# The states of a pair of heads in four products over both heads' columns in place of eight with the heads apart

## The chip, the cores and the metric

The kernel runs on one core of one Trainium2 chip, as one launch. The metric is the device time of that launch in microseconds (us); lower is better. Three runs of the kernel before took 1297.08, 1298.88 and 1294.29 us, a median of 1297.08.

## The reference, cut to what matters

The program is two layers of a small model on 4 sequences of 512 tokens with 256 channels. The part that the change touches is the first layer's mixer, a state-space scan with 32 heads of 8 channels and 64 states each. In chunks of tokens, every head sums its tokens' inputs into a state:

```python
decay_to_end = jnp.exp(cum[:, :, -1:, :] - cum)
S = jnp.einsum('bcqh,bcqhn,bcqhp->bchnp', decay_to_end, Br, xr)
...
_, Hprev = jax.lax.scan(step, h0, (jnp.moveaxis(A_chunk, 1, 0), jnp.moveaxis(S, 1, 0)))
...
y_inter = jnp.einsum('bcqh,bcqhn,bchnp->bcqhp', jnp.exp(cum), Cr, Hprev)
```

Here b is the sequence, c the chunk, q the token in the chunk, h the head, n one of 64 states and p one of 8 channels. The kernel uses chunks of 64 tokens, so a sequence has 8 chunks. After the mixer come a gated MLP, eight experts, a second mixer and eight more experts; none of these is touched.

## The kernel before, in words

All engines walk one list of pieces, `ORDER`, each taking the pieces that concern it, and they meet at semaphores. The mixer's heads are worked on in pairs: 16 pairs for each of 4 sequences, 64 units u in all, and four pairs make a quad. In one step of the list TensorE (PE) does this:

- `proj` for unit u (helper `product`, L353): the projections B and C of the pair, 2 x 2 products of 512 columns. ScalarE (ACT, L629) copies each out with the first tap of a convolution, and VectorE (DVE, L842) adds three more taps to each.
- `mix` for unit u-2 (L443 to L455): the states. It waits for `btok_read`.
- `dots` for unit u-1 (L421 to L437): 16 products of 64x64 for the scores within a chunk, which wait for the DVE's taps. After a wait for `state_read` (L439), four transposes (L441) turn the pair's B into tokens by states, in PSUM bank 6. ACT copies that to `btok` (L739).

At quad ends there follow `intra` (L466) and `inter` (L479), products into strips of 32 output partitions, and at sequence ends the gating and `join`.

The states live in bank 6 too. `btok` holds, for a tile t of 128 tokens, 128 columns: 64 states of the first head, then 64 of the second. `x_dec` (written by GpSimd, POOL, at L1161) holds the tokens' inputs times their decay, with the axes (tile and pair, r, h, c): r says which 64-token chunk of the tile, with the other chunk's tokens zero, h is the head and c its 8 channels. Each product has `btok` as the stationary operand and `x_dec` as the moving one. Before, head h's product takes the 64 columns of `btok` of that head and the 16 columns (r, c) of `x_dec` of that head, and writes 64 partitions of bank 6. That is 4 tiles x 2 heads = 8 products, each with half the array's columns. Then ACT (L745) copies the 128x64 result to `sums`, of which DVE's scan (L934) makes the running states, and counts `state_read` up by one.

A float32 product shows as two records (a weight load and a matmul each) in the trace: the 512 products of L453 are 1024 matmul records.

Of the kernel before, what the change touches and what calls it, by code (L numbers as in the profile page):

```python
# [11 lines left out]
ACT = mybir.ActivationFunctionType  # L12

P = 128
N_SEQ, SEQ, D = 4, 512, 256
TILES = SEQ // P
KD = D // P
HEADS, STATE, HDIM = 32, 64, 8
PAIRS = HEADS // 2
# [13 lines left out]
CHUNKS = SEQ // CHUNK  # L33
# [85 lines left out]
def build(nc, dram, out):  # L119
    with ExitStack() as ctx:  # L120
# [11 lines left out]
        banks = [ctx.enter_context(nc.psum_tensor(f"bank{i}", [P, 512], F32)) for i in range(4)]  # L132
# [53 lines left out]
        x_dec = [carve(4 * TILES * 2 * PW).rearrange("p (n r h c) -> p n r h c", r=2, h=2, c=HDIM) for _ in range(2)]  # L186
# [3 lines left out]
        btok = [carve(SEQ) for _ in range(2)]  # L190
        sums = [carve(QS) for _ in range(2)]
# [158 lines left out]
        def tensor(e):  # L350
# [5 lines left out]
            for piece in ORDER:  # L356
                kind, g = piece[0], piece[-1]
                if kind in ("turn0", "turn"):
# [4 lines left out]
                    if piece == ("turn", "m", 0):  # L363

                        e.wait_ge(dots_read, N_SEQ * PAIRS)
                        e.wait_ge(state_read, N_SEQ * PAIRS)
                        e.wait_ge(comb_done, N_SEQ * QUADS)
                    for k in range(KD):
                        psum, sig = take_bank(e, (*piece, k))
                        for t in range(TILES):  # L370
                            ins = e.transpose(psum[:, t * P:(t + 1) * P],  # L371
                                              normed_of(norm)[:, t, k * P:(k + 1) * P], ident)
                        ins.then_inc(sig, 1)
                elif kind == "zx":
# [5 lines left out]
                    for t in range(TILES):  # L380
                        ins = product(psum, [(hT[:, k, t * P:(t + 1) * P], w_in0[:, k, COL_DT:N_IN])
                                             for k in range(KD)], slice(t * HEADS, (t + 1) * HEADS))
# [8 lines left out]
                elif kind == "soft":  # L391
                    xT = x_mem[g % 2].rearrange("p (k n) -> p k n", k=KD)
                    wait_read(e, "x", g, KD - 1)
                    for half in range(2):
                        psum, sig = take_bank(e, ("xtok", g, half))
                        for t in range(2):
                            for k in range(KD):
                                ins = e.transpose(psum[:, (t * KD + k) * P:(t * KD + k + 1) * P],
                                                  xT[:, k, (2 * half + t) * P:(2 * half + t + 1) * P], ident)
                        ins.then_inc(sig, 1)  # L400
                elif kind == "sums":
# [5 lines left out]
                    for r in range(2):  # L407
                        ins = e.matmul(psum[:, (2 + r) * P:(3 + r) * P], const("parity")[:, r:r + 1].to_broadcast([P, P]),
                                       a, start=True, stop=True)
# [3 lines left out]
                elif kind == "proj":  # L413
                    u, m, hT = g, g % PAIRS, hT0[g // PAIRS % 2]
# [6 lines left out]
                elif kind == "dots":  # L421


                    u = g
# [5 lines left out]
                    for c in range(TILES):  # L430
                        for r in range(2):
                            cols = slice(c * P + r * CHUNK, c * P + (r + 1) * CHUNK)
                            for h in range(2):
                                part = slice(h * STATE, (h + 1) * STATE)
                                ins = e.matmul(dots_mem[r * CHUNK:(r + 1) * CHUNK, h, c * CHUNK:(c + 1) * CHUNK],  # L435
                                               BT[part, cols], CT[part, cols], start=True, stop=True)
                    ins.then_inc(dots_done, 1)  # L437
                    if u >= 1:
                        e.wait_ge(state_read, u)  # L439
                    for c in range(TILES):  # L440
                        ins = e.transpose(banks[6][:, c * P:(c + 1) * P], BT[:, c * P:(c + 1) * P], ident)  # L441
                    ins.then_inc(btok_done, 1)
                elif kind == "mix":  # L443

                    u, quad, q = g, g // 4, g % 4
                    if q == 0:
                        e.wait_ge(quad_done, 5 * (quad + 1))
                    e.wait_ge(btok_read, u + 1)
                    into = banks[6][:, 0:HDIM * CHUNKS].rearrange("p (c t r) -> p t r c", t=TILES, r=2)
                    for t in range(TILES):  # L450
                        for h in range(2):
                            part = slice(h * STATE, (h + 1) * STATE)
                            ins = e.matmul(into[part, t, :, :], btok[u % 2][:, t * P + h * STATE:t * P + (h + 1) * STATE],  # L453
                                           x_dec[quad % 2][:, t * 4 + q, :, h, :], start=True, stop=True)
                    ins.then_inc(state_done, 1)  # L455
                elif kind == "intra":

                    quad = g
# [3 lines left out]
                    for h in range(2):  # L462
                        for t in range(TILES):
                            for q in range(4):
                                E = decay[(4 * quad + q) % 8].rearrange("p (h t i) -> p h t i", h=2, t=TILES)
                                ins = e.matmul(banks[7][32 * q:32 * q + 2 * PW, t * CHUNK:(t + 1) * CHUNK],  # L466
                                               x_padded[quad % 2][:, t * 4 + q, 3 * h * HDIM:(3 * h + 4) * HDIM],
                                               E[:, h, t, :], start=(h == 0 and t == 0), stop=(h == 1),
                                               skip_group_check=True)
                    ins.then_inc(intra_done, 1)  # L470
                elif kind == "inter":
                    quad = g
                    e.wait_ge(scanned, 2 * (quad + 1))
                    for t in range(TILES):
                        for r in range(2):
                            c = 2 * t + r
                            for q in range(4 if c else 0):
                                at = (1 - r) * 2 * QS + q * CHUNKS + c - 1
# [3 lines left out]
                                               start=False, stop=(r == 1), skip_group_check=True)  # L482
# [46 lines left out]
                elif kind == "expert0":  # L529
# [9 lines left out]
                    if ex > 0:  # L539
# [4 lines left out]
                        for half in range(2):  # L544
                            psum, sig = take_bank(e, ("proj0", g, ex - 1, half))
                            for i in range(2):
                                t = 2 * half + i
# [27 lines left out]
                elif kind == "out1":  # L575
# [3 lines left out]
                    for half in range(2):  # L579
                        psum, sig = take_bank(e, ("N", g, half), 6 + half)  # L580
                        for i in range(2):
                            t = 2 * half + i
# [41 lines left out]
        def scalar(e):  # L624
# [8 lines left out]
            for piece in ORDER:  # L633
# [106 lines left out]
                elif kind == "mix":  # L740
                    u, quad, q = g, g // 4, g % 4
                    if quad >= 2 and q == 0:
                        e.wait_ge(scanned, 2 * (quad - 1))
                    e.wait_ge(state_done, u + 1)
                    e.activation(sums[quad % 2].rearrange("p (x q c) -> p x q c", x=HDIM, q=4)[:, :, q, :],  # L745
                                 banks[6][:, 0:HDIM * CHUNKS].rearrange("p (x c) -> p x c", x=HDIM),
                                 ACT.Copy).then_inc(state_read, 1)
                elif kind == "inter":
                    quad = g
                    e.wait_ge(rows_in[quad % 2], 16 * (quad // 2 + 1))  # L750
# [79 lines left out]
        def vector(e):  # L830
# [43 lines left out]
            for piece in ORDER:  # L874
# [48 lines left out]
                elif kind == "intra":  # L923

                    quad = g
                    if quad == 0:
                        e.wait_ge(cleared, 4)
                    e.wait_ge(state_read, 4 * (quad + 1))
                    e.wait_ge(quad_done, 5 * (quad + 1))
                    if quad >= 1:  # L930
                        e.wait_ge(inter_done, quad)
# [427 lines left out]
```

## Time and profile before

| | |
|---|---|
| median of 3 runs | 1297.08 us |
| profiled execution, device time | 1297.8 us |
| its span, first to last instruction | 1296.0 us |
| PE, share of the span busy | 87% |
| DVE | 59% |
| ACT | 35% |
| POOL | 31% |
| mean granted TensorE clock | 0.917 |

The first mixer is the stretch from about 47 to 500 us; the change lies wholly in it. Shares of the whole span mix stages, so a stage is read by its own waits and by the chain of work that ended last. The profiled execution is 0.7 us above the median of the runs.

### The profile page before, as it was taken

To read this page: it belongs to the slowest core of one execution; us is meant where nothing else is said; L and a number is where in the kernel's file an instruction comes from. 1 tells how busy PE (TensorE), PEld (TensorE's weight loads), DVE (VectorE), ACT (ScalarE), POOL (GpSimd) and SP (SyncE) were. 2 spreads that over 40 slices of the span, in tenths; PEclk is the share of its full clock that TensorE was granted. 3 is DMA by queue.
4 is the path that set the end of the run, shared out by engine and by line. 5 is a ranking of instruction groups with operands and counts; after the bars stand their busy time and mean duration, and the time that the engine had idled before them with its cause. 6 is when DMAs were issued, how large, how long until landed. Compare 5 with 4: busy or idle time off the path is not lost.

```text
span 1296.0 us, 20685 instructions
## 1 busy us (share of the span) xinstructions
PE 1122.4 (87%) x8273; PEld 662.7 (51%) x8280; DVE 765.8 (59%) x1585; ACT 457.4 (35%) x789; POOL 398.2 (31%) x451
## 2 busy tenths in 40 slices
PE   4798998999899994999999999997897774947996
PEld 2455555555555553466556666555555422514342
DVE  1596798789868893232334343664647566664563
ACT  3445653644454442211211112451153271370220
POOL 1436155435516352010112433224414202202111
PEclk9899999999999996999999999998898796877676
DMA  7201111012102322100002200000000000000000
GB/s 265 71 27 42 45 47 54 26 53 75 43 6 81 107 59 85 59 1 1 1 0 64 47 1 1 1 1 1 1 0 1 1 0 0 17 1 0 17 17 16
DMA packets 33952, 43.10 MB, mean 33 GB/s; under 512 B 15168, under 2 KB 21568, under 8 KB 33216
## 3 DMA queue, kind: packets, MB, share of 16 engines
q1 hardware_dynamic: 33424, 40.21, 9.5%
q0 software_dynamic: 432, 1.57, 0.7%
q8 instruction: 65, 1.06, 0.3%
q14 instruction: 31, 0.25, 0.1%
HBM read 38.87 MB, written 2.36 MB: 32 GB/s over the span
## 4 chain that ended last, share of the span: by engine, by line
PE 60%; DVE 14%; issue 14%; POOL 5%; SPq 3%; ACT 3%; DMA 1%; POOLq 0%; DVEq 0%; ACTq 0%
PE bank L353 41%; PE dots_mem L353 13%; DVE area L842 4%; DVE rowB L842 2%; SPq L1252 2%; POOL area L1182 1%; PE dots_mem L435 1%; PE bank L441 1%; PE bank L453 1%; DVE stats L850 1%; POOL X L1192 1%; DVE wide L842 1%; SPq L1224 1%; PE bank L371 1%; POOL area L1136 1%
## 5 line engine op out<-in xcount | busy, mean ns | idle before, releaser
L353 PE MATMUL bank<-hT,w_in 128*128 128x512 f32 x708 | 328.8, 609 | 8.5 <-DVE rowB L842 7.6
L353 PEld LDWEIGHTS bank<-hT,w_in 128*128 128x128 f32 x708 | 132.4, 195 | 150.0 <-issue 136.4
L842 DVE SCALAR_TENSOR_TENSOR area<-bank,params,area 128x510 f32<-128x510 f32 (+2 forms) x219 | 160.9, 740 | 30.8 <-ACT area L629 30.6
L842 DVE SCALAR_TENSOR_TENSOR rowB<-bank,params,rowB 128x511 f32<-128x511 f32 (+2 forms) x192 | 142.1, 740 | 39.6 <-ACT rowB L629 39.3
L1136 POOL TENSOR_TENSOR area<-area,consts 128x512 f32<-128x512 f32 x64 | 83.3, 1301 | 180.3 <-DMA area<-cum_rows 180.3
L1126 POOL TENSOR_SCALAR stats<-stats 128x4 f32<-128x4 f32 x40 | 8.4, 209 | 383.0 <-DVE stats L854 306.8
L1177 POOL TENSOR_TENSOR quad_mem<-quad_mem 128x512 f32<-128x512 f32 x64 | 68.8, 1085 | 128.5 <-ACT quad_mem L772 128.5
L353 PE MATMUL bank<-w_in,quad_mem 128*128 128x256 f32 x344 | 81.6, 389 | 6.5 <-POOL quad_mem L1177 3.5
L629 ACT ACTIVATE rowB<-bank,params 128x512 f32<-128x512 f32 x64 | 49.6, 776 | 101.2 <-PE bank L353 101.2
L629 ACT ACTIVATE area<-bank,params 128x512 f32<-128x512 f32 x73 | 56.7, 776 | 68.8 <-PE bank L353 68.8
L353 PEld LDWEIGHTS bank<-w_in,quad_mem 128*128 128x128 f32 x344 | 66.9, 196 | 25.2 <-issue 12.1
L1046 DVE SCALAR_TENSOR_TENSOR quad_mem<-bank,route,quad_mem 128x256 f32<-128x256 f32 x72 | 31.1, 477 | 78.5 <-PE bank L353 78.4
L1141 POOL TENSOR_TENSOR area<-area,smalls 128x512 f32<-128x512 f32 x64 | 68.7, 1074 | 5.0
L453 PEld LDWEIGHTS bank<-quad_mem 128*64 128x64 f32 x1024 | 35.7, 140 | 53.1 <-issue 44.0
L353 PE MATMUL bank<-y_mem,area 128*128 128x256 f32 x128 | 35.7, 447 | 30.0 <-POOL area L1182 30.0
L772 ACT ACTIVATE quad_mem<-bank 128x512 f32<-128x512 f32 x44 | 25.8, 594 | 91.1 <-PE bank L353 91.1
L353 PE MATMUL bank<-quad_mem,XN 128*128 128x512 bf16 x87 | 33.7, 517 | 27.2 <-DVE quad_mem L1099 26.8
L1192 POOL TENSOR_TENSOR X<-X,to_add 128x256 f32<-128x256 f32 x64 | 46.4, 748 | 35.2 <-DVE to_add L1003 35.2
L1182 POOL TENSOR_TENSOR area<-area 128x512 f32<-128x512 f32 x16 | 24.1, 1537 | 97.8 <-DVE area L1075 97.8
L441 PE MATMUL bank<-consts,rowB 128*128 128x128 f32 x256 | 43.4, 293 | 11.2 <-ACT quad_mem L745 11.1
L827 ACT ACTIVATE rowB<-bank 128x512 f32<-128x512 f32 x28 | 16.7, 597 | 94.7 <-PE bank L353 94.7
L353 PEld LDWEIGHTS bank<-y_mem,area 128*128 128x128 f32 x128 | 29.0, 230 | 37.7 <-POOL area L1182 21.8
(227 smaller groups left out, 1986.4 us busy)
## 6 DMA issues: line engine op xcount, KB each, us to landing
area<-cum_rows SPq DMA_DIRECT2D x128, 128.0 KB, 3.0
w_in<-in_w_in SPq DMA_DIRECT2D x9, 512.0 KB, 7.5
X<-in_x SPq DMA_DIRECT2D x4, 512.0 KB, 10.9
quad_mem<-cum_rows SPq DMA_DIRECT2D x16, 128.0 KB, 3.4
y_mem<-quad_mem SPq DMA_DIRECT2D x128, 16.0 KB, 1.9
w_in<-in_w_fc SPq DMA_DIRECT2D x1, 2048.0 KB, 8.2
w_in<-in_w_proj SPq DMA_DIRECT2D x1, 2048.0 KB, 12.1
out_x<-X SPq DMA_DIRECT2D x4, 512.0 KB, 2.9
```

The lines of the kernel that those rows point to most:

```text
L353: ins = e.matmul(psum[:, cols], lhsT, rhs, start=(i == 0), stop=(i == len(pairs) - 1))
L441: ins = e.transpose(banks[6][:, c * P:(c + 1) * P], BT[:, c * P:(c + 1) * P], ident)
L453: ins = e.matmul(into[part, t, :, :], btok[u % 2][:, t * P + h * STATE:t * P + (h + 1) * STATE], x_dec[quad % 2][:, t * 4 + q, :, h, :], s ...
L629: e.activation(dst, psum[:, :], ACT.Identity, bias=b, scale=w).then_inc(conv_begun, 1)
L842: ins = e.scalar_tensor_tensor(out=dst[:, s:SEQ], in0=banks[b][:, 0:SEQ - s], scalar=w(TAPS - 1 - s), in1=dst[:, s:SEQ], op0=ALU.mult, op1 ...
L1046: ins = e.scalar_tensor_tensor(out=y[:, t, :], in0=src, scalar=wt, in1=y[:, t, :], op0=ALU.mult, op1=ALU.add)
L1136: e.tensor_tensor(E8, E8, const("future").unsqueeze(1).to_broadcast([P, 2 * TILES, CHUNK]), ALU.add).then_inc(masked, 1)
L1141: e.tensor_tensor(E, E, smalls[s % 2][:, 2, :, 2 * m:2 * m + 2].rearrange("p t h -> p h t").unsqueeze(3) .to_broadcast([P, 2, TILES, CHUNK ...
L1177: e.tensor_tensor(h[:, k, :], h[:, k, :], h[:, k, :], ALU.mult).then_inc(hidden_sq, 1)
L1182: e.tensor_tensor(sg[:, c, :], sg[:, c, :], xc[:, c, :], ALU.mult).then_inc(comb1, 1)
L1192: e.tensor_tensor(row, row, to_add[n % 2][:, :], ALU.add).then_inc(added, 1)
L1252: e.dma_start(y_bufs[s % 2][at:at + PW, Q // 2, :].rearrange("p (t r i) -> p r t i", r=2, i=CHUNK) [:, r], y_quad[quad % 2][32 * q + r * P ...
```

## The change

One product now takes all 128 columns of `btok` (both heads) and all 32 columns (r, h, c) of `x_dec`. It computes four blocks of which two are wanted: the first head's states by the first head's inputs (partitions 0 to 63, columns h = 0) and the second head's by the second's (partitions 64 to 127, h = 1). The two cross blocks are written to bank 6 and never read. So four products are left of eight, twice as wide in both operands. The two wanted blocks lie in different columns, so ACT copies them with two instructions of 64 partitions x 64 columns, each counting `state_read`; every wait for it counts to twice as much.

```diff
-                        e.wait_ge(state_read, u)
+                        e.wait_ge(state_read, 2 * u)
...
-                    into = banks[6][:, 0:HDIM * CHUNKS].rearrange("p (c t r) -> p t r c", t=TILES, r=2)
-                    for t in range(TILES):
-                        for h in range(2):
-                            part = slice(h * STATE, (h + 1) * STATE)
-                            ins = e.matmul(into[part, t, :, :], btok[u % 2][:, t * P + h * STATE:t * P + (h + 1) * STATE],
-                                           x_dec[quad % 2][:, t * 4 + q, :, h, :], start=True, stop=True)
+
+                    into = banks[6][:, 0:2 * HDIM * CHUNKS].rearrange("p (h c t r) -> p t r h c", h=2, t=TILES, r=2)
+                    for t in range(TILES):
+                        ins = e.matmul(into[:, t, :, :, :], btok[u % 2][:, t * P:(t + 1) * P],
+                                       x_dec[quad % 2][:, t * 4 + q, :, :, :], start=True, stop=True)
                     ins.then_inc(state_done, 1)
...
-                    e.activation(sums[quad % 2].rearrange("p (x q c) -> p x q c", x=HDIM, q=4)[:, :, q, :],
-                                 banks[6][:, 0:HDIM * CHUNKS].rearrange("p (x c) -> p x c", x=HDIM),
-                                 ACT.Copy).then_inc(state_read, 1)
+                    for h in range(2):
+                        rows, at = slice(h * STATE, (h + 1) * STATE), h * HDIM * CHUNKS
+                        e.activation(sums[quad % 2].rearrange("p (x q c) -> p x q c", x=HDIM, q=4)[rows, :, q, :],
+                                     banks[6][rows, at:at + HDIM * CHUNKS].rearrange("p (x c) -> p x c", x=HDIM),
+                                     ACT.Copy).then_inc(state_read, 1)
...
-                    e.wait_ge(state_read, 4 * (quad + 1))
+                    e.wait_ge(state_read, 8 * (quad + 1))
```

On PE, in the step of a unit in the first quad, before (rows are line, operation, output and operands, moving shape of the output, and how many in a row):

```order
L353 MATMUL bank<-hT,w_in 128x512 x4
L453 MATMUL bank<-quad_mem 64x2x8 x8
L435 MATMUL dots_mem<-area,rowB 64x64 x16
L441 MATMUL bank<-consts,rowB 128x128 x4
L466 MATMUL bank<-area,quad_mem 32x64 x32
```

and with the change (its lines below L450 stand one higher):

```order
L353 MATMUL bank<-hT,w_in 128x512 x4
L452 MATMUL bank<-quad_mem 128x2x16 x4
L435 MATMUL dots_mem<-area,rowB 64x64 x16
L441 MATMUL bank<-consts,rowB 128x128 x4
L465 MATMUL bank<-area,quad_mem 32x64 x32
```

Nothing has moved: eight products over 64 partitions and 2x8 columns have become four over 128 partitions and 2x16 columns, in the same place.

On ACT, in one such step, before (with the semaphores that each waits for):

```order
L629 ACTIVATE rowB<-bank,params 128x512 [waits bank3_written,btok_done]
L629 ACTIVATE area<-bank,params 128x512 [waits bank0_written,inter_done]
L745 ACTIVATE quad_mem<-bank 128x8x8 [waits state_done]
L735 ACTIVATE area<-area 128x512 [waits masked]
L739 ACTIVATE quad_mem<-bank 128x512 [waits btok_done,state_done]
```

and with the change:

```order
L628 ACTIVATE rowB<-bank,params 128x512 [waits bank3_written,btok_done]
L628 ACTIVATE area<-bank,params 128x512 [waits bank0_written,inter_done]
L746 ACTIVATE quad_mem<-bank 64x8x8 [waits state_done]
L746 ACTIVATE quad_mem<-bank 64x8x8
L734 ACTIVATE area<-area 128x512 [waits masked]
L738 ACTIVATE quad_mem<-bank 128x512 [waits btok_done,state_done]
```

The copy of the states has become two copies in a row, the second without a wait, ahead of the exponential (L735 before, L734 now) and of the copy of `btok`. VectorE, GpSimd and the DMA queue issue what they issued before.

## Rows read from the trace of the kernel before

**Rows 1.** Stretches: us; busy us (x) of PE, PEld, DVE, ACT, POOL; PEclk; DMA share; GB/s.

```profile
272.00:385.00 113.00, 105.00 (x1398) 62.21 (x1396) 90.41 (x151) 56.70 (x111) 53.67 (x58) 0.98 0.16 48
...
301.18:306.40 5.22, 5.22 (x62) 2.93 (x61) 4.25 (x8) 2.79 (x5) 4.87 (x7) 1.00 0.00 0
496.57:499.37 2.80, 2.80 (x80) 2.63 (x80) 1.37 (x2) 0.22 (x1) 0.00 (x0) 0.50 0.08 18
```

**Rows 2.** Timeline of PE, one unit: start us, us, line, operation, out<-in, shape, records.

```profile
301.18 0.64 PE L453 MATMUL bank<-quad_mem 128*64 128x16 f32 x16
301.75 0.69 PE L435 MATMUL dots_mem<-area,rowB 64*64 64x64 f32 x32
302.38 0.66 PE L441 MATMUL bank<-consts,rowB 128*128 128x128 f32 x4
302.87 3.60 PE L353 MATMUL bank<-hT,w_in 128*128 128x512 f32 x8
```

**Rows 3.** The chain of work that ended last, 47 to 505 us: shares by line.

```profile
by line: PE bank L353 33.2%; issue 18.7%; DVE area L842 7.4%; DVE rowB L842 5.7%; SPq L1252 4.9%; PE dots_mem L435 3.9%; PE bank L441 3.8%; PE bank L453 3.6%; DVE wide L842 2.2%; SPq L1224 2.2%; POOL area L1136 2.0%; PE bank L479 1.7%; DMA
```

**Rows 4.** Waits of PE, 47 to 505 us: us in total, times, longest.

```profile
PE bank L441 <- ACT quad_mem L745: 11.1, 4, 3.4
PE bank L353 <- DVE rowB L842: 7.6, 9, 1.5
```

**Rows 5.** Timeline of PE: full-width weights under few moving columns.

```profile
355.70 1.97 PE L353 MATMUL bank<-w_in,hT 128*128 128x32 f32 x16
357.51 10.55 PE L353 MATMUL bank<-hT,w_in 128*128 128x512 f32 x24
...
367.98 0.64 PE L453 MATMUL bank<-quad_mem 128*64 128x16 f32 x16
...
695.79 1.85 PE L353 MATMUL bank<-w_router,hT 128*128 128x8 f32 x16
```

**Rows 6.** Groups by line and shape: records, busy us, mean ns, idle before.

```profile
L453 PE MATMUL bank<-quad_mem 128*64 128x16 f32 x1024 | 42.0, 213 | 5.5 <-POOL quad_mem L1163 4.8 <-ACT quad_mem L739 0.7
```

**Rows 7.** Timeline of PE: the transposes, followed by products into narrow strips.

```profile
312.82 0.66 PE L441 MATMUL bank<-consts,rowB 128*128 128x128 f32 x4
313.41 1.10 PE L466 MATMUL bank<-area,quad_mem 128*32 128x64 f32 x64
```

**Rows 8.** Timeline of ACT and PE around the copy of the states.

```profile
302.02 0.21 ACT L745 ACTIVATE quad_mem<-bank 128x64 f32<-128x64 f32 x1
302.12 0.63 ACT L735 ACTIVATE area<-area 128x512 f32<-128x512 f32 x1
...
339.22 0.22 ACT L745 ACTIVATE quad_mem<-bank 128x64 f32<-128x64 f32 x1
...
339.49 0.66 PE L441 MATMUL bank<-consts,rowB 128*128 128x128 f32 x4 [3.42 <-ACT quad_mem L745]
...
490.93 0.65 PE L453 MATMUL bank<-quad_mem 128*64 128x16 f32 x16
...
491.62 0.22 ACT L745 ACTIVATE quad_mem<-bank 128x64 f32<-128x64 f32 x1 [0.61 <-PE bank L453]
```

**Rows 9.** Timeline of PE: states at the ends of two stretches, and waits.

```profile
56.96 0.99 PE L453 MATMUL bank<-quad_mem 128*64 128x16 f32 x16 [4.77 <-POOL quad_mem L1163]
...
383.19 0.65 PE L453 MATMUL bank<-quad_mem 128*64 128x16 f32 x16
...
437.16 0.65 PE L453 MATMUL bank<-quad_mem 128*64 128x16 f32 x16
...
440.85 3.72 PE L353 MATMUL bank<-w_out,y_mem 128*128 128x256 f32 x16 [0.84 <-POOL y_mem L1171]
...
471.26 0.65 PE L453 MATMUL bank<-quad_mem 128*64 128x16 f32 x16
...
481.71 0.65 PE L453 MATMUL bank<-quad_mem 128*64 128x16 f32 x16
...
496.57 1.04 PE L453 MATMUL bank<-quad_mem 128*64 128x16 f32 x16 [0.75 <-ACT quad_mem L739]
```

More of the change, by code:

```diff
@@ L365, in tensor @@
                         e.wait_ge(dots_read, N_SEQ * PAIRS)
-                        e.wait_ge(state_read, N_SEQ * PAIRS)
+                        e.wait_ge(state_read, 2 * N_SEQ * PAIRS)
                         e.wait_ge(comb_done, N_SEQ * QUADS)
```

## The prediction

> **What bounds the kernel now.** I read four views: the stretches, the timeline of TensorE (PE) over one unit, the waits, and the chain of work that ended last.
>
> In the first mixer PE is busy for 105.00 of 113.00 us, with DVE second at 90.41 and ACT at 56.70 [rows 1]. One quiet unit, from one unit's states to the next's, takes 5.22 us, and PE has no gap in it [rows 1]: states at 301.18, scores at 301.75, transposes at 302.38, the next projections at 302.87, and the next states at 306.40 [rows 2]. So a unit without a neighbour's trouble costs what PE's pieces cost, and the states are 0.57 of 5.22 us.
>
> That does not hold for all 64 units. The chain gives the states (L453) 3.6% of the 458 us from 47 to 505 [rows 3]: 16.5 us, at 0.57 each some 28 units. Around the sequence ends the chain runs over DVE's taps instead, and PE waits there: four times, 11.1 us in all, for ACT's copy of the states, which stands behind work that DVE is late with, and nine times, 7.6 us, for DVE to free a bank [rows 4]. A mix that grows just ahead of such a wait only shortens it.
>
> **The change on PE.** Two records per product: 16 records of 64 weight columns and 16 moving columns become 8 records of 128 and 32.
>
> Before, the group lasts 0.64 us and one record 0.213 [rows 2, 6], so records start (0.64 - 0.21)/15 = 0.029 us apart. From the last start to the scores remain 0.57 - 15 x 0.029 = 0.135 us.
>
> The new shape stands elsewhere in the trace: the step-size projection has 128x128 float32 weights under 32 moving columns. Its 16 records take from 355.70 to 357.51, which is 0.113 us each [rows 5]. With 8 moving columns, in a router, 16 records take 1.85 us with the last one's end, so at most 0.116 each [rows 5]. Four times fewer columns hardly help, so the full-width weights set this time, not the columns streamed. I take 0.113: 8 x 0.113 = 0.90 us.
>
> The Trainium skill ("TensorE: Matmul & The Clock Gate", LDWEIGHTS) has a weight load cost its columns divided by 1.2 GHz, 107 ns for 128 and 53 for 64. By that the states would take 16 x 53 = 8 x 107 = 0.85 us before and after, and the change would be worth nothing. The trace agrees for 128 columns (0.113) and not for 64 (0.029, about half of 0.053). Another page ("TensorEngine Tiling (Array Packing)", Key Properties) speaks against the change: different tiles load weights and multiply in parallel. Before, the two heads sit in two column tiles; after, there is one full-width tile. No row shows a 64-column tile alone.
>
> The borders change too. Transposes to full-width projections take 0.49 us (302.38 to 302.87) [rows 2], transposes to narrow strips 0.59 (312.82 to 313.41) [rows 7]: going from full width to tiles costs 0.10. Such a border now stands behind the states, and goes from ahead of them. What it costs there: 8 projection records to the states take 3.53 us (302.87 to 306.40) [rows 1, 2], 24 take 10.47 (357.51 to 367.98) [rows 5], so 16 take 6.94, one 0.434, eight 3.47, and the border 0.06.
>
> Per unit: 0.90 + 0.10 - 0.06 - 0.57 = **+0.37 us**. If instead only the old tail of 0.135 follows the last record, with 0.014 for 16 more columns (0.434/512 each), it is 7 x 0.113 + 0.149 - 0.06 - 0.57 = **+0.31**. The first takes its border from other successors, the second from another width; both are equally near, and I take +0.34.
>
> **The change on ACT.** A second copy of 64 partitions by 64 elements: as many elements per partition as now, so 0.21 us, and it can start 0.10 behind the first, as the exponential does now (302.02, 302.12) [rows 8]. PE waits for both before the transposes. New timing from the start of the states: last record at 7 x 0.113 = 0.79, ending about 0.28 later (the length of a record in the step-size group, 1.97 - 15 x 0.113 [rows 5]); ACT reacts 0.04 after the end, as at 490.93 + 0.65 = 491.58 against 491.62 [rows 8], so the first copy starts at 1.11, the second at 1.21 and ends at 1.42; PE goes on 0.05 after such an end (339.22 + 0.22 against 339.49 [rows 8]), at 1.47. PE itself arrives after the states (0.91 to 0.97) and the scores (302.38 - 301.75 = 0.63): 1.54 to 1.60. So the copy hides, by only 0.07 to 0.13 us. Where PE already waits for ACT (four times), it costs 0.10 each: +0.4 us. ACT's other work has room (56.70 of 113). DVE, POOL and the DMA queue issue the same; the bank's other readers see no new wait.
>
> **How many units pay.** The 28 on the chain do. From 383.19 to 437.16 lie ten states, and PE waits for no engine until 0.84 us at 440.85 [rows 9], though the chain is drawn over the DMA queue; 0.84 / 0.34 is 2.5, so I count 8 of the ten. From 471.26 to 481.71 are three more [rows 9] ahead of the last projections: 3. The last one, at 496.57, is followed by the final scan: 1. That is 40. The other 24 stand before PE's waits [rows 4] and are eaten by them. The first and the last states run at low granted clock, the last at 0.50 [rows 1], where the group takes 1.04 us, not 0.64 [rows 9]; I let their +0.34 double: +0.7.
>
> Sum: 40 x 0.34 = 13.6, + 0.4, + 0.7 = **+14.7 us**. On the profiled execution (device time 1297.8) that gives 1312.5; it stands 0.7 above the median 1297.08, so the forecast is **1312 us**.
>
> Bounds: below, only the chain's 28 at +0.31 and no extras, +8.7, 1305.8; above, all 64 at +0.37 and the extras, 23.7 + 1.1 = +24.8, 1321.9.
>
> **The rivals.**
>
> *A record costs a fixed time (faster).* If the wide record starts as soon after the last as the narrow one does, 0.029, the states take 7 x 0.029 + 0.149 = 0.35 us, and with the border gone the unit gains 0.57 + 0.06 - 0.35 = 0.28; 40 units give -11.2, or **1286**. It decides below 7x + 0.149 = 0.63, a record of 0.069 us. For it: 213 ns per record whatever is in it looks like a fixed cost, and 16 records become 8 [rows 6]. Against it: both full-width rows, 0.113 and at most 0.116 [rows 5]. The Trainium skill ("TensorEngine Tiling (Array Packing)", Instruction Overhead) has such a rule, about 60 cycles per matmul whatever its columns below that; the trace shows 0.029 and 0.113 for two widths. Chance 0.10.
>
> *Weights cost by the column (no change).* If 128 columns cost twice the 0.029 of 64, a record is 0.058, and a unit gains 0.63 - 7 x 0.058 - 0.149 = 0.08; 40 units give -3, **1294**. For it: the products do the same wanted work. Against it: the same two rows. Chance 0.05.
>
> *All units pay (slower still).* If the waits at the sequence ends are not eaten but pushed along, because DVE there is fed by the late projections, 64 x 0.34 + 1.1 = +22.9, **1320**. Against it: the longest wait is 3.4 us [rows 4], ten times what one unit adds. Chance 0.10.
>
> *The second copy becomes a wait.* If ACT reacts 0.2 us later than worked out, PE stands 0.1 us more per paying unit, +4, **1316**. Its point is the 0.07 to 0.13 us above. Chance 0.10.
>
> **How the numbers follow.** About 0.3%, 4 us, is what a measurement can tell. The forecast has 0.65; with the two slower rivals, slower has 0.85, faster 0.10, no change 0.05. From 1304 to 1322 the range holds the forecast's bounds, rounded down a little for the few units that DVE might hide more, and both slower rivals.
>
> **What would show it.** In the changed profile: 512 matmul records of 128 columns at L452, starting 0.11 us apart; 0.91 to 0.97 us from the states' start to the scores; a quiet unit of 5.53 to 5.59 us in place of 5.22; 128 copies of 0.21 us at L746; the four waits for ACT (11.1 us in all) shorter by up to 0.6 each, none new for ACT in quiet units. It is wrong if the states take 0.57 us or less, or if quiet units grow and the whole does not.

## The result, and the profile after

The changed kernel takes **1309.58 us** (median of 4 runs, 1308.06 to 1310.00) against 1296.96 (4 runs of the kernel before, beside it): a ratio of 1.0097, interval 1.0077 to 1.0116, or 12.6 us more. The forecast was 1312, in a range from 1304 to 1322. The profiled execution of the changed kernel took 1308.06 us, its span 1306.3; of it PE is busy 87%, DVE 59%, ACT 37%, POOL 31%.

The timeline of PE over one quiet unit of the changed kernel, with the next states as its end; it answers to [rows 2]:

```profile
71.23 0.97 PE L452 MATMUL bank<-quad_mem 128*128 128x32 f32 x8
72.14 0.69 PE L435 MATMUL dots_mem<-area,rowB 64*64 64x64 f32 x32
72.77 0.66 PE L441 MATMUL bank<-consts,rowB 128*128 128x128 f32 x4
73.26 3.60 PE L353 MATMUL bank<-hT,w_in 128*128 128x512 f32 x8
76.69 0.97 PE L452 MATMUL bank<-quad_mem 128*128 128x32 f32 x8
```

The unit takes 76.69 - 71.23 = 5.46 us, where it took 5.22. From the states to the scores pass 0.91 us instead of 0.57: +0.34. From the projections to the next states pass 3.43 instead of 3.53: -0.10. Scores and transposes take what they took. PE has no gap in the unit, as before. That is **+0.24 us per quiet unit**.

Inside the group, the same timeline over short stretches, from the group's start to just behind its first, second, third and fourth record, and from 71.60 to its end:

```profile
71.23 0.19 PE L452 MATMUL bank<-quad_mem 128*128 128x32 f32 x1
71.23 0.30 PE L452 MATMUL bank<-quad_mem 128*128 128x32 f32 x2
71.23 0.42 PE L452 MATMUL bank<-quad_mem 128*128 128x32 f32 x3
...
71.60 0.61 PE L452 MATMUL bank<-quad_mem 128*128 128x32 f32 x4
```

Each record from the second on ends about 0.11 us behind the one before it: 0.30 to 0.42, and the last four take 0.61 with the last one's own length. With eight records and starts from 71.23 to 71.93, the first gap is 0.03 and the other six are 0.111 each: 0.03 + 6 x 0.111 = 0.70. From the last start to the scores remain 0.21.

The groups by line and shape of the changed kernel, which answer to [rows 6] (records, busy us, mean ns, idle before):

```profile
L452 PE MATMUL bank<-quad_mem 128*128 128x32 f32 x512 | 64.0, 269 | 5.2 <-POOL quad_mem L1164 4.5 <-ACT quad_mem L738 0.7
L746 ACT ACTIVATE quad_mem<-bank 64x64 f32<-64x64 f32 x128 | 27.9, 218 | 9.4 <-PE bank L452 7.2
```

512 records instead of 1024, and 64.0 us busy instead of 42.0. The 128 copies are there, 0.22 us each.

The waits of PE from 47 to 515 us, against [rows 4]:

```profile
PE bank L441 <- ACT quad_mem L746: 9.5, 3, 3.2
PE bank L353 <- DVE rowB L843: 5.3, 6, 1.2
```

Three waits for ACT's copy in place of four, 1.6 us less in all; six for DVE in place of nine, 2.3 us less. Longer states ate into them, and nothing new stands beside them.

The chain of work that ended last, 47 to 515 us, shares by line, against [rows 3]:

```profile
by line: PE bank L353 40.5%; issue 18.2%; PE bank L452 6.1%; DVE area L843 5.7%; PE bank L441 5.2%; PE dots_mem L435 4.6%; DVE rowB L843 3.8%; PE bank L465 2.2%; DVE wide L843 2.2%; ACT area L628 2.1%; PE bank L478 2.1%; SPq L1253 2.1%; POO
```

The states hold 6.1% of 468 us, 28.5 us, where they held 16.5. PE's lines have grown and DVE's have shrunk: the chain now runs over PE in more places.

Unit by unit, the scores of the changed kernel start later than before by 0.32 us in the first unit, whose scores stand ahead of any changed product (the first states start at 57.00 against 56.96), by 2.41 in the third, 3.81 in the ninth, 5.93 in the 25th, 8.27 in the 41st and 11.16 in the 63rd; the last `inter` starts at 511.73 instead of 499.37, 12.4 us later. Behind it the program takes 794.6 us to its end against 796.6, work that the change does not touch, so the spans differ by only 10.3; in the nine other runs that leave this part alone it took from 796.1 to 799.3, so a difference of 2 us there is taken as scatter.

Two places are dearer than a quiet unit: the beginning and the end of the mixer, at low clock. The timeline of PE at the beginning, changed kernel:

```profile
57.00 1.58 PE L452 MATMUL bank<-quad_mem 128*128 128x32 f32 x8 [4.49 <-POOL quad_mem L1164]
58.51 1.13 PE L435 MATMUL dots_mem<-area,rowB 64*64 64x64 f32 x32
...
60.48 5.46 PE L353 MATMUL bank<-hT,w_in 128*128 128x512 f32 x8
```

and the same projections before, for comparison:

```profile
59.85 3.91 PE L353 MATMUL bank<-hT,w_in 128*128 128x512 f32 x8
```

The stretches of one microsecond around them, changed kernel (PE's granted clock is the third number from the end):

```profile
60.00:61.00 1.00, 1.00 (x5) 0.82 (x4) 0.47 (x1) 0.28 (x1) 0.92 (x2) 0.50 0.00 0
...
63.00:64.00 1.00, 1.00 (x3) 0.44 (x2) 0.00 (x0) 0.00 (x0) 1.00 (x2) 0.50 0.00 0
64.00:65.00 1.00, 1.00 (x4) 0.50 (x3) 0.00 (x0) 0.78 (x1) 1.00 (x2) 0.89 0.00 0
```

After the wait of 4.49 us the granted clock stays at 0.50 (1.2 GHz) until a little past 64 us, 7 us after PE went on; before, it had left that level at about 60.5, 3.5 us after PE went on at 56.96. So the projections behind the first states took 5.46 us instead of 3.91. That the wide states are what made the stay longer is not shown: in the run of the section on the full-width projections (e7), whose states are those of the kernel before, the same stay is long too.

```profile
54.00 1.04 PE L460 MATMUL bank<-quad_mem 128*64 128x16 f32 x16 [5.38 <-POOL quad_mem L1169]
...
56.94 4.97 PE L353 MATMUL bank<-hT,w_in 128*128 128x512 f32 x8
```

```profile
58.00:59.00 1.00, 1.00 (x2) 0.46 (x2) 0.00 (x0) 0.00 (x0) 1.00 (x2) 0.50 0.00 0
59.00:60.00 1.00, 1.00 (x2) 0.29 (x1) 0.00 (x0) 0.00 (x0) 0.92 (x2) 0.65 0.00 0
```

There the clock was at 0.50 until about 59.7, 5.7 us after PE went on, and the projections took 4.97 us. At the end of the mixer, changed kernel:

```profile
507.83 1.91 PE L452 MATMUL bank<-quad_mem 128*128 128x32 f32 x8 [0.75 <-ACT quad_mem L738]
509.68 1.94 PE L465 MATMUL bank<-area,quad_mem 128*32 128x64 f32 x64
```

The last states take 1.85 us to the next group, about 0.9 more than before.

### The profile page after: what moved, and what is told of

Read it like the earlier page. It is cut to its first block, busy times and chain, and to the rows that moved or that the text cites. A ratio compares the mean times of both kernels' runs of the same rounds, so it can differ in the third digit from the quotient of the medians.

```text
span 1306.3 us, 19732 instructions
## 1 busy us (share of the span) xinstructions
PE 1142.3 (87%) x7768; PEld 697.4 (53%) x7768; DVE 769.2 (59%) x1585; ACT 483.9 (37%) x853; POOL 398.8 (31%) x451
## 4 chain that ended last, share of the span: by engine, by line
PE 65%; issue 13%; DVE 11%; POOL 5%; ACT 3%; SPq 1%; DMA 1%; POOLq 0%; DVEq 0%; ACTq 0%
PE bank L353 44%; PE dots_mem L353 13%; DVE area L843 3%; PE bank L452 2%; PE bank L441 2%; PE dots_mem L435 2%; POOL area L1183 1%; DVE rowB L843 1%; DVE stats L851 1%; POOL X L1193 1%; PE bank L371 1%; ACT area L628 1%; PE bank L465 1%; DVE wide L843 1%; PE bank L478 1%
## 5 line engine op out<-in xcount | busy, mean ns | idle before, releaser
L1137 POOL TENSOR_TENSOR area<-area,consts 128x512 f32<-128x512 f32 x64 | 83.1, 1298 | 181.0 <-DMA area<-cum_rows 181.0
L452 PEld LDWEIGHTS bank<-quad_mem 128*128 128x128 f32 x512 | 68.3, 195 | 35.7 <-issue 28.9
L452 PE MATMUL bank<-quad_mem 128*128 128x32 f32 x512 | 64.0, 269 | 5.2 <-POOL quad_mem L1164 4.5
```

The lines of the kernel that those rows point to most:

```text
L452: ins = e.matmul(into[:, t, :, :, :], btok[u % 2][:, t * P:(t + 1) * P], x_dec[quad % 2][:, t * 4 + q, :, :, :], start=True, stop=True)
L1137: e.tensor_tensor(E8, E8, const("future").unsqueeze(1).to_broadcast([P, 2 * TILES, CHUNK]), ALU.add).then_inc(masked, 1)
```

## The experiments

The theory, A where an expectation uses letters: records of 64 weight columns were cheap because the two heads sat in different column tiles, and one tile loads its weights while the other multiplies; the change gave that up. Rivals for where the loss comes from: narrow weights are cheap by themselves; the moving columns, or the wider stride at which the bank is written; ACT's second copy; a longer stay at low clock. Each kernel is compared with runs of the kernel before on the same chip.

### The heads in turn (e1_heads_in_turn)

The kernel before, with the same eight products in another order: four of one head, then four of the other, so that the column tile changes once instead of at each product.

```diff
-                    for t in range(TILES):
-                        for h in range(2):
-                            part = slice(h * STATE, (h + 1) * STATE)
+                    for h in range(2):
+                        part = slice(h * STATE, (h + 1) * STATE)
+                        for t in range(TILES):
```

> The kernel before, its eight products per unit issued head by head (four of the first head, then four of the second) instead of head and head in turn. Theory A (two column tiles work beside each other, and the change gives that up): with one tile eight records long there is nothing to overlap, so records start 0.05 us or more apart instead of 0.029, the group takes 0.8 us or more instead of 0.64, a quiet unit 5.4 or more instead of 5.22, and the time is 1305 to 1312 us. Theory B (a narrow record is cheap and a full-width one dear whatever stands beside it): 0.029 apart, 5.22 per unit, 1297 us.

Measured: 1305.90 us against 1297.96, ratio 1.0063 (1.0042 to 1.0085). PE's timeline, and the group by line:

```profile
73.37 0.90 PE L453 MATMUL bank<-quad_mem 128*64 128x16 f32 x16
74.20 0.69 PE L435 MATMUL dots_mem<-area,rowB 64*64 64x64 f32 x32
...
L453 PE MATMUL bank<-quad_mem 128*64 128x16 f32 x1024 | 57.7, 212 | 6.3 <-POOL quad_mem L1163 5.6 <-ACT quad_mem L739 0.7
```

The group takes 0.90 us instead of 0.64 [rows 2], so records start on average (0.90 - 0.21)/15 = 0.046 us apart instead of 0.029. A quiet unit takes 5.47 us, +0.25: per quiet unit as much as the change costs, with the same work, the same copies and the same instructions. In the time it is about 8 us against 12.6, partly because the stretch from the first to the third states grew here only by two quiet units (12.47 us against 11.95 before; 14.23 in the changed kernel).

The mean of 0.046 hides two paces. The timeline from the group's start to growing distances behind it, heads in turn:

```profile
73.37 0.29 PE L453 MATMUL bank<-quad_mem 128*64 128x16 f32 x2
73.37 0.35 PE L453 MATMUL bank<-quad_mem 128*64 128x16 f32 x3
73.37 0.40 PE L453 MATMUL bank<-quad_mem 128*64 128x16 f32 x4
73.37 0.66 PE L453 MATMUL bank<-quad_mem 128*64 128x16 f32 x12
```

and the same before, heads alternating:

```profile
301.18 0.29 PE L453 MATMUL bank<-quad_mem 128*64 128x16 f32 x4
301.18 0.35 PE L453 MATMUL bank<-quad_mem 128*64 128x16 f32 x6
301.18 0.41 PE L453 MATMUL bank<-quad_mem 128*64 128x16 f32 x8
```

Every 0.058 us one record ends in the first kernel, and two, one of each head by their order, in the second. In the middle of the group e1 too is at the double pace (eight records in 0.26 us, where the heads overlap), and its last four are single again. So a 64-column record costs 0.058 us while one head works alone, about half of the 0.111 of a 128-column one, and 0.029 only where two heads run side by side. What the order of the heads gives is shown by this run, and it contradicts narrow weights being cheap by themselves. A head's column tile and the half of the bank that it writes go together in all these kernels, so no run tells the two apart. The Trainium skill ("TensorEngine Tiling (Array Packing)", Key Properties), by which different tiles load and multiply in parallel, agrees with this run. The rule of "TensorE: Matmul & The Clock Gate" (LDWEIGHTS) in the Trainium skill, 53 ns for a 64-column load, is near the 0.058 of one head alone and far from the 0.029 of alternating tiles.

### Sixteen moving columns (e4_sixteen_moving)

The changed kernel with full-width weights, but only the first head's 16 moving columns, which both copies then read. It leaves out the second head's wanted block, so the second head's states are taken from the wrong inputs.

```diff
-                        ins = e.matmul(into[:, t, :, :, :], btok[u % 2][:, t * P:(t + 1) * P],
-                                       x_dec[quad % 2][:, t * 4 + q, :, :, :], start=True, stop=True)
+                        ins = e.matmul(into[:, t, :, 0, :], btok[u % 2][:, t * P:(t + 1) * P],
+                                       x_dec[quad % 2][:, t * 4 + q, :, 0, :], start=True, stop=True)
...
-                        rows, at = slice(h * STATE, (h + 1) * STATE), h * HDIM * CHUNKS
+                        rows, at = slice(h * STATE, (h + 1) * STATE), 0
```

> The changed kernel with full-width weights but only the first head's 16 moving columns. It leaves out the second head's own inputs. If the full-width weights set the price of a record, records stay 0.09 to 0.10 us apart and the time is 1308 to 1310 us. If the doubled moving columns or their strided way into PSUM cost it, records fall to 0.05 or so, and the time to 1302 or less.

Measured: 1309.38 us, ratio 1.0084 (1.0055 to 1.0114).

```profile
75.32 0.96 PE L452 MATMUL bank<-quad_mem 128*128 128x16 f32 x8
76.21 0.69 PE L435 MATMUL dots_mem<-area,rowB 64*64 64x64 f32 x32
```

From states to scores pass 0.89 us, against 0.91 with 32 columns. Halving what streams gives back 0.02 us of 0.34: the weights' width sets the price, not the moving columns or the wider stride. The records start 0.111 us apart as with 32 columns, not the 0.09 to 0.10 that was expected; what is saved lies behind the last start.

### Narrow products with two copies (e2_two_copies)

The changed kernel's layout of the bank and its two copies, but the eight narrow products, heads alternating, as before.

```diff
-                        ins = e.matmul(into[:, t, :, :, :], btok[u % 2][:, t * P:(t + 1) * P],
-                                       x_dec[quad % 2][:, t * 4 + q, :, :, :], start=True, stop=True)
+                        for h in range(2):
+                            part = slice(h * STATE, (h + 1) * STATE)
+                            ins = e.matmul(into[part, t, :, h, :], btok[u % 2][:, t * P + h * STATE:t * P + (h + 1) * STATE],
+                                           x_dec[quad % 2][:, t * 4 + q, :, h, :], start=True, stop=True)
```

> The changed kernel with the eight narrow products of before, written into its new layout, so that of the change only the two copies on ACT are left. If the second copy hides as the prediction had it, 0.1 us at each of four waits: 1297 to 1298 us, and PE waits for ACT as before. If the second copy is a part of the loss: 1300 us or more, with new waits of PE for it in quiet units.

Measured: 1302.85 us (12 runs), ratio 1.0036 (1.0017 to 1.0055). PE's weight loads and ACT in one quiet unit:

```profile
75.43 0.44 ACT L748 ACTIVATE quad_mem<-bank 64x64 f32<-64x64 f32 x2
...
75.93 0.42 PEld L441 LDWEIGHTS bank<-consts,rowB 128*128 128x128 f32 x4 [0.15 <-ACT quad_mem L748]
```

Two copies take 0.44 us, so the second starts some 0.22 behind the first; the prediction had 0.10. Behind the short states PE waits for it: a quiet unit takes 5.31 us, +0.09, and from the 17th to the 23rd unit +0.14 to +0.15. So the second copy alone is a cost with the states as they were. As a measure of ACT's share in the changed kernel the run misses, since there the states end later for PE too; the next run is that measure.

### One copy (e3_one_copy)

The changed kernel with one copy of 128 partitions that counts `state_read` up by two. It takes the cross block for the second head, so that head's states are not the wanted ones.

```diff
-                    for h in range(2):
-                        rows, at = slice(h * STATE, (h + 1) * STATE), h * HDIM * CHUNKS
-                        e.activation(sums[quad % 2].rearrange("p (x q c) -> p x q c", x=HDIM, q=4)[rows, :, q, :],
-                                     banks[6][rows, at:at + HDIM * CHUNKS].rearrange("p (x c) -> p x c", x=HDIM),
-                                     ACT.Copy).then_inc(state_read, 1)
+                    e.activation(sums[quad % 2].rearrange("p (x q c) -> p x q c", x=HDIM, q=4)[:, :, q, :],
+                                 banks[6][:, 0:HDIM * CHUNKS].rearrange("p (x c) -> p x c", x=HDIM),
+                                 ACT.Copy).then_inc(state_read, 2)
```

> The changed kernel with one copy of 128 partitions on ACT instead of two of 64. It leaves out the second head's states: the copy takes the cross block for them. If the second copy hides: 1309 us, as the changed kernel, at most 1 less. If the copy is a part of the loss: 1306 or less.

Measured: 1308.27 us, ratio 1.0079 (1.0054 to 1.0104), which overlaps the changed kernel's. In its trace the quiet units still come 0.235 us later each, and from the third unit's scores to the 63rd's the delay grows by 8.69 us, against 8.75 with two copies. The second copy explains next to nothing of the loss. In the changed kernel it just fits:

```profile
72.25 0.46 ACT L746 ACTIVATE quad_mem<-bank 64x64 f32<-64x64 f32 x2
72.73 0.63 ACT L734 ACTIVATE area<-area 128x512 f32<-128x512 f32 x1
```

The copies end at 72.71, and PE goes on to the transposes at 72.77, which is 0.63 behind its scores: its own time.

### The states twice (e5_states_twice)

The kernel before with its eight products issued twice, to count the units that pay.

```diff
-                    for t in range(TILES):
+                    for t in [*range(TILES), *range(TILES)]:
```

> The kernel before with the eight narrow products of each unit issued twice, so that the states grow by 16 x 0.029 = 0.46 us in every unit and nothing else changes. If some 40 of 64 units pay and the waits at the sequence ends eat the rest: 40 x 0.46 = 18.6 us more, 1316 us. If all pay: 64 x 0.46 = 29.7, 1327 us. If only the 28 units on the drawn chain pay: 13, 1310 us.

Measured: 1315.70 us against 1299.99, ratio 1.0118 (1.0096 to 1.0141), 15.4 us.

```profile
75.58 1.11 PE L453 MATMUL bank<-quad_mem 128*64 128x16 f32 x32
```

16 more records cost 1.11 - 0.64 = 0.47 us, again 0.029 each, and a quiet unit takes 5.69. By the times, 15.4/0.47 = 33 units pay (27 to 39 by the interval); in the trace the delay grows by 17.41 us from the third unit's scores to the 63rd's, 37 units' worth. All 64 would be 30 us: ruled out.

### PE kept busy ahead of the first states (e6_kept_busy, e6b_kept_busy_again, e10_changed_again, e8_before_kept_busy)

The changed kernel, with work of no use in place of most of PE's wait ahead of the first states; e8 is the same edit on the kernel before, e10 the changed kernel itself once more.

```diff
+                    if u == 0:
+                        for _ in range(2):
+                            product(banks[7], [(w_in0[:, k, COL_B:COL_B + P], hT0[0][:, k, :]) for k in range(KD)])
```

> The changed kernel with two projections more (into an unused PSUM bank) in the wait ahead of the first states, so that PE does not stand still there. In the profiles with full-width states the granted clock stays at 0.50 some 3 us longer after that wait than in the kernel before, and the second unit's scores come 2 us later. If that is a part of the loss, and it is due to the standstill: the second unit is 2 us earlier, and the time 1307 to 1308 us. If it is chance: 1309 to 1310 us, as the changed kernel.

Measured: 1305.92 us against 1299.99, ratio 1.0047 (1.0029 to 1.0065). In its trace the second unit's projections run in 3.60 us, at full clock, and the scores behind them come 2.9 us earlier than in the changed kernel's. That looked like a loss of some 6 us to low clock. So it was run again, beside the changed kernel itself:

> The changed kernel once more, beside the two that follow. If its loss is 0.97% of the kernel before: 12 to 13 us above it. If the loss of the first comparison was partly chance: 8 us or less.

> The changed kernel with two projections more in the wait ahead of the first states, once more. If the longer stay at the low granted clock is a part of the loss, it is 2 to 6 us below the changed kernel of the same comparison; if not, within 1 us of it.

> The kernel before with the same two projections in the same wait. Its states are narrow, and its granted clock was low for 3.6 us there. If the narrow states suffer less from the low clock: 0 to 1.5 us below the kernel before, so that the two kernels differ less when both are kept busy (10 to 11 us). If both gain alike: the difference stays 12 to 13 us.

Measured, all against 1297.98: the changed kernel again 1308.58, ratio 1.0077 (1.0059 to 1.0095); kept busy, 1308.44, ratio 1.0079 (1.0066 to 1.0092); the kernel before kept busy, 1296.77, ratio 0.9989 (0.9978 to 1.0000). Side by side the filler gains the changed kernel nothing in the times. The first run and its repetition contradict each other there. The repeated changed kernel itself came at 10 us, between what the two theories had said of it, and the two kernels kept busy differ by 11.7 us, again between what the expectation of e8 had for either theory.

The traces say more. The stretch from the first to the third states (PE's busy time comes behind the length, its granted clock is the third number from the end): before, changed, changed and kept busy (e6b), before and kept busy (e8), and e7, which has the states of before and no filler.

```profile
56.96:68.91 11.95, 11.95 (x120) 7.14 (x120) 6.56 (x11) 4.90 (x9) 11.64 (x13) 0.86 0.09 32
57.00:71.23 14.23, 14.23 (x104) 8.99 (x105) 6.70 (x11) 5.67 (x11) 13.84 (x15) 0.76 0.09 31
57.33:68.35 11.02, 11.02 (x104) 6.98 (x105) 6.70 (x11) 5.67 (x11) 10.71 (x11) 1.00 0.10 34
55.42:65.87 10.45, 10.45 (x121) 5.87 (x121) 6.50 (x11) 4.90 (x9) 10.14 (x10) 1.00 0.13 44
54.00:67.06 13.06, 13.06 (x120) 7.58 (x120) 6.56 (x11) 4.90 (x9) 12.75 (x14) 0.78 0.09 32
```

PE has no gap in any of them. With the filler the clock is at 1.00 throughout, and the changed kernel takes 3.2 us less (2.9 against the repeat without filler, 13.95), the kernel before 1.5 less. In e7 the low clock costs 2.6 with narrow states: how much it costs differs from kernel to kernel, and the width alone doesn't say it. From the first states to the last `inter` pass 452.8 and 451.7 us with the filler, 454.7 and 456.0 without. Behind that the executions scatter by up to 3.6 us (794.6 to 798.2), which can hide such a gain. What the low clock costs of the whole time lies between nothing (side by side) and some 4 us (1.0077 less 1.0047 of 1298), and these runs don't settle it.

### The full-width projections by halves (e7_projections_by_halves, e9_halves_kept_busy)

If alternating column tiles are what made the states cheap, products that stand full-width elsewhere should gain by being split. The kernel before, untouched in its states; the step-size projection and both routers [rows 5] go in two halves of 64 weight columns that alternate. e9 is the same with the filler of e6.

```diff
+            def by_halves(psum, hT, t, w, cols):
+                for k in range(KD):
+                    for half in range(2):
+                        rows = slice(half * 64, (half + 1) * 64)
+                        ins = e.matmul(psum[rows, cols], hT[:, k, t * P + half * 64:t * P + (half + 1) * 64], w[:, k, :],
+                                       start=(k == 0), stop=(k == KD - 1), skip_group_check=True)
+                return ins
...
-                        ins = product(psum, [(hT[:, k, t * P:(t + 1) * P], w_in0[:, k, COL_DT:N_IN])
-                                             for k in range(KD)], slice(t * HEADS, (t + 1) * HEADS))
+                        ins = by_halves(psum, hT, t, w_in0[:, :, COL_DT:N_IN], slice(t * HEADS, (t + 1) * HEADS))
...
-                        ins = product(psum, [(hT[:, k, t * P:(t + 1) * P], w[:, k, :]) for k in range(KD)],
-                                      slice(t * EXPERTS, (t + 1) * EXPERTS))
+                        ins = by_halves(psum, hT, t, w, slice(t * EXPERTS, (t + 1) * EXPERTS))
```

> The kernel before, with the change turned round elsewhere: the step-size projection and the two routers, which have full-width weights under 32 or 8 moving columns, split into two 64-column halves that alternate. If two tiles side by side make narrow records cheap: 16 records of 0.113 become 32 of 0.03 to 0.036, plus a border of 0.1 to 0.2 us, 0.5 to 0.7 us less at each of 12 places, and 1290 to 1294 us if most of them are on the path. If twice the records cost as much or more: 1297 us or above.

Measured: **1286.34 us** against 1299.99, ratio 0.9904 (0.9884 to 0.9925): faster than both kernels.

```profile
116.48 1.13 PE L360 MATMUL bank<-w_in,hT 128*64 128x32 f32 x32
117.53 7.99 PE L353 MATMUL bank<-hT,w_in 128*128 128x512 f32 x18
...
691.39 1.11 PE L360 MATMUL bank<-w_router,hT 128*64 128x8 f32 x32
```

The step-size projection takes 1.05 us to the next group where it took 1.81, a router 1.11 with its last record where it took 1.85 [rows 5], with twice the records. To the next group, ten of the four step-size and eight router groups save 0.67 to 0.77 each, one router 1.18 and the first group of all, at low clock, 1.59. The first, and the same one before:

```profile
17.72 1.92 PE L360 MATMUL bank<-w_in,hT 128*64 128x32 f32 x32 [0.78 <-ACT hT L666]
```

```profile
17.72 3.62 PE L353 MATMUL bank<-w_in,hT 128*128 128x32 f32 x16 [0.78 <-ACT hT L660]
```

That is 9.9 us in all; the measured gain is 12.5 (9.8 to 15.1), and where the rest lies was not traced.

> The kernel before with the step-size projection and the routers in alternating halves, and two projections more in the wait ahead of the first states. If the two gains add: 12 to 14 us below the kernel before, 1284 to 1287 us. If the first sequence's wait eats the second: 12 us below.

Measured: 1284.66 against 1297.98, ratio 0.9902 (0.9889 to 0.9915), which overlaps the run without the filler: no gain from it is shown in the times here either.

## Why the prediction was right, and where its terms were off

**What bounds the stage: right.** A quiet unit is PE's pieces end to end, and its growth is that of the states and their borders.

**Eight records at 0.113: right in price, one too many.** The records start 0.111 us apart, but the first pair only 0.03: 0.70 us to the last start instead of 0.79. A full price per record was charged for the first as well, which comes ready loaded from under the projection's tail. The end of the group, 0.21 to the scores, is between the two tails of the working (0.113 + 0.10, and 0.149), at its upper end. States to scores took 0.91. The 0.91 to 0.97 named for it is not what the working gives, which is 0.94 (7 x 0.113 + 0.149) to 1.00 (0.90 + 0.10); 0.91 has the border ahead taken off (0.57 + 0.34), which lies before the states. That the measured time meets its lower end is luck: the working is too long by 0.03 to 0.09, mainly the first gap.

**The border ahead: mis-sized.** It was put at -0.06 and is -0.10, the same size as [rows 7] gave for transposes to strips. With the states this makes +0.24 per unit where +0.34 was taken, below the lower of the two workings, +0.31; the quiet unit is 5.46, not 5.53 to 5.59.

**The units that pay: right.** From the third unit's scores to the 63rd's the delay grows by 11.16 - 2.41 = 8.75 us, 36 units at 0.24, where 40 were counted; in the trace of the repeated changed kernel (e10) it grows by 10.61, 44 units; doubled states give 33 by the times and 37 by the trace. The waits at sequence ends shrank, as said, and the rival in which all units pay is out. So the main term is about 9 to 11 us where 13.6 was written.

**ACT's second copy: right that it hides, for a reason that was off.** It was put 0.10 behind the first, as the exponential stands behind the copy [rows 8], and starts about 0.24 behind it. The first copy in turn came sooner, 1.02 us after the states' start (71.23 to 72.25) and not 1.11, so the second ends at 1.48 where 1.42 was worked out, and PE arrives at 1.54: the slack of 0.07 to 0.13 is 0.01, with the 0.05 that PE takes to go on. It would have cost 0.09 to 0.15 per unit behind the short states (e2), and costs about nothing behind the long ones (e3). The waits for ACT show no extra 0.1.

**Low clock: mis-sized in the profiled execution.** +0.7 was allowed. In the trace the first two units lose 2.41 us, of which two quiet units explain 0.5, and the last states lose 0.9: together about 2.8. At half clock the last states take 1.85 us where 0.91 is their time at full clock; that the projections behind the first ones would run at that clock for more than 3 us longer was in no term, and it can come with narrow states too (e7). So the 14.7 of the prediction came out near 12.4 at the last `inter`, with a main term too large and this one too small: that the forecast is off by only 2.4 us of 12.6 rests in part on these two errors offsetting each other, which is luck. How much of the low clock stays in the medians is open (e6, e6b).

**The rivals.** The fixed price per record is out: 269 ns is the mean record, 0.111 the distance. So is the price by the column as it was counted, by which a 128-column record would be 0.058, twice 0.029. Its idea was near, its number not: one head alone pays 0.058 for 64 columns (e1) and the full width 0.111, but the 0.029 was two heads side by side, and that is what the change gave up.

## What to carry to other kernels

Merging two narrow products into one wide one is no saving where float32 weights set the pace: 16 records in two alternating column tiles took 0.57 us, 8 of full width 0.91. Where a full-width product streams few columns, try the opposite, two 64-column halves that alternate, which here took 1% off the whole kernel. Before such an edit look at the distance of starts within the group rather than at the mean length of a record, and at the widths of the groups on both sides.

## What the runs showed that was not expected

- The order of the same eight narrow products is worth 0.25 us per quiet unit, 0.6% of the kernel (e1): per quiet unit as much as the change, in the time two thirds of it.
- Going from a full-width group to a narrow one costs 0.10 us, as the border ahead of the states (3.53 to 3.43) shows beside [rows 7]. The way back was not measured by itself.
- After the same kind of wait, PE stayed at 1.2 GHz for 3.5 us in the kernel before, 7.2 in the changed one and 5.7 in e7, which has the states of before.
- Two copies of 64 partitions in a row start 0.22 to 0.24 us apart on ACT, while an exponential starts 0.10 behind a copy [rows 8].
